# A decoder layer on one core: the shared expert gathered behind the last pass, and the key and value projections in 64-channel chunks

## The edit

The shared expert leaves the passes. The normed input is kept in `base_all` in place of `x2`; behind the cross attention of the last pass a pipeline over the eight entries turns it (`xs`), projects it (`up`), applies ScalarE's Silu and one multiply (`hidden`), projects it down and adds it to `base_all` (`down`). Each `down` waits for the scatters of its entry.

The context and its weights are laid out in chunks of 64 channels, the context in both halves of the 128 rows. Keys and values are computed for two outputs at once: the upper row half feeds one PSUM bank, the lower half another. The second half of the values goes through VectorE's banks and is copied by VectorE (`take_vals`) in slot 0 of the cross attention; it was copied by ScalarE. `choose 1`, the last `moment` and a `split` move into the tail of a pass.

```diff
-        steps.append(("vals", 2))
         for n in range(CROSS_SLOTS):
             steps.append(("cross", n))
             if n == 0:
-                steps.append(("vals", 3))
+                steps += [("vals", 1), ("take_vals", 0)]
             steps.append(("attend", n))
...
+        steps += [("xs", 0), ("xs", 1)] + [("out2", q) for q in range(4)]
+        steps += [("norm2", 0), ("up", 0), ("norm2", 1), ("x2t", 0), ("gate", 0), ("choose", 0), ("up", 1), ("xs", 2),
+                  ("choose", 1), ("place", 0), ("place", 1), ("hidden", 0), ("hidden", 1)]
+        for b in range(2, B):
+            steps += [("up", b), ("down", b - 2)] + [("xs", b + 1)] * (b + 1 < B - 1) + [("hidden", b)]
+        return steps + [("down", B - 2), ("down", B - 1), ("place", 2)]
...
-            ("queries", 0), ("keys", 3), ("queries", 1), ("rest2", 0), ("rest2", 1), ("rest2", 2), ("rest2", 3), ("place", 1), ("silu", 0), ("shared", 1), ("place", 2)]
+            ("queries", 0), ("moment", 1), ("take_moment", 1), ("split", 0), ("queries", 1), ("rest2", 0), ("rest2", 1), ("rest2", 2), ("rest2", 3), ("place", 1), ("place", 2)]
...
-        wkv_s = sb("wkv_s", [CP, 2, 2 * XH * XD])
+        wkv_s = sb("wkv_s", [P, CC, XH * XD])
...
-        ct = sb("ct", [CP, 2, T])
+        ct = sb("ct", [P, CC, T])
...
                 def keys(n):
...
-                    o = a_free("k", n)
+                    o = a_free("k", 2 * n), a_free("k", 2 * n + 1)
                     for c in range(2):
-                        for k in range(2):
-                            mm = pe.matmul(o[:, c * T:(c + 1) * T],
-                                           wkv_s[:, k, (2 * n + c) * P:(2 * n + c + 1) * P], ct[:, k, :],
-                                           start=(k == 0), stop=(k == 1))
-                    mm.then_inc(a_ready, 1)
+                        cols = slice((2 * n + c) * P, (2 * n + c + 1) * P)
+                        for k in range(CC):
+                            for f in range(2):
+                                r = slice(f * XD, (f + 1) * XD)
+                                mm = pe.matmul(o[f][:, c * T:(c + 1) * T], wkv_s[r, k, cols], ct[r, k, :],
+                                               start=(k == 0), stop=(k == CC - 1))
...
+                def shared_hidden(b):
+                    dve.wait_ge(sil_ready, b + 1)
+                    tt(hid[:, b % 2, :], bank[u.a_bank("up", b)][:, T:2 * T], sil[:, b % 2, :], ALU.mult
+                       ).then_inc(a_done, 1)
+
+                def shared_down(b):
+                    dve.wait_ge(scattered, 16 * TT * K * (b + 1))
+                    base = base_all[:, b, :, :].rearrange(flat)
+                    tt(base, ready("down", b)[:, :], base, ALU.add).then_inc(d_done, 1)
```

More of the change, by code:

```diff
@@ L45 @@
 C = 192
-CP = C // 2
+CC = C // XD
 E, K, CAP, I = 32, 4, 256, 128
@@ L55 @@
 RING = 4
-S_STEPS, X_STEPS, N_STEPS, SPLIT_STEPS = 4, 23, 7, 8
+S_STEPS, X_STEPS, N_STEPS, SPLIT_STEPS = 4, 21, 7, 8
 PAIRS, GROUPS = XH // 2, XH // 4
@@ L74, in schedule @@
                  ("take_proj", 0), ("wide1", 0), ("wide1", 1), ("take_proj", 1), ("wide1", 2), ("wide1", 3), ("vproj", 0),
-                 ("rest1", 0), ("rest1", 1), ("rest1", 2), ("rest1", 3)] + [("keys", c) for c in range(4)] +
+                 ("rest1", 0), ("rest1", 1), ("rest1", 2), ("rest1", 3)] + [("keys", c) for c in range(2)] +
                 [("wide2", 0), ("take_v", 0), ("wide2", 1), ("rest2", 0), ("rest2", 1), ("wide2", 2), ("wide2", 3),
@@ L86, in schedule @@
                    17: [("moment", 0), ("take_moment", 0), ("wide2", 0)], 18: [("rest1", 2), ("rest1", 3), ("wide2", 1)],
-                   19: [("moment", 1), ("take_moment", 1), ("split", 0), ("wide2", 2)], 20: [("wide2", 3)]}
[1 row of a table added]
     beside_self = {1: [("out2", 0)], 3: [("out2", 1)], 5: [("out2", 2)], 7: [("out2", 3)], 8: [("norm2", 0)],
-                   10: [("norm2", 1)], 13: [("x2t", 0)], 14: [("shared", 0)], 15: [("gate", 0)], 16: [("choose", 0)],
-                   18: [("choose", 1)]}
-    own = {16: [("keys", 0), ("keys", 1)], 17: [("sums", 0)], 18: [("keys", 2)], 19: [("turn_out", 0)]}
+                   10: [("norm2", 1)], 13: [("x2t", 0)], 15: [("gate", 0)], 16: [("choose", 0)]}
+    own = {16: [("keys", 0)], 17: [("sums", 0)], 18: [("keys", 1)], 19: [("turn_out", 0)]}
     if cross_part:
-        steps.append(("vals", 2))
         for n in range(CROSS_SLOTS):
@@ L100, in schedule @@
             if n == 0:
-                steps.append(("vals", 3))
+                steps += [("vals", 1), ("take_vals", 0)]
             steps.append(("attend", n))
     if not self_part:
-        return steps + [("out2", q) for q in range(4)] + [("norm2", 0), ("norm2", 1), ("x2t", 0), ("gate", 0), ("choose", 0), ("choose", 1),
-                        ("place", 0), ("shared", 0), ("place", 1), ("silu", 0), ("shared", 1), ("place", 2)]
+        steps += [("xs", 0), ("xs", 1)] + [("out2", q) for q in range(4)]
[4 more added lines that the diff above has]
+        return steps + [("down", B - 2), ("down", B - 1), ("place", 2)]
     steps += [("turn_heads", w) for w in range(4)]
@@ L115, in schedule @@
         steps += [k for k in own.get(n, []) if cross_part or k[0] != "keys"]
-    tail = [("vproj", 0), ("outputs", 0), ("take_v", 0), ("out", 0), ("vals", 0), ("norm1", 0), ("vals", 1), ("place", 0),
-            ("queries", 0), ("keys", 3), ("queries", 1), ("rest2", 0), ("rest2", 1), ("rest2", 2), ("rest2", 3), ("place", 1), ("silu", 0), ("shared", 1), ("place", 2)]
-    steps += [k for k in tail if (cross_part if k[0] in ("keys", "place", "silu", "shared") else
-                                  next_part if k[0] in ("vproj", "take_v", "rest2") else True)]
+    tail = [("vproj", 0), ("outputs", 0), ("choose", 1), ("take_v", 0), ("out", 0), ("vals", 0), ("norm1", 0), ("place", 0),
+            ("queries", 0), ("moment", 1), ("take_moment", 1), ("split", 0), ("queries", 1), ("rest2", 0), ("rest2", 1), ("rest2", 2), ("rest2", 3), ("place", 1), ("place", 2)]
+    steps += [k for k in tail if (cross_part if k[0] in ("choose", "place") else
+                                  next_part if k[0] in ("vproj", "take_v", "rest2", "moment", "take_moment", "split") else True)]
     return steps
@@ L162, in plan @@
         elif name == "keys":
-            a.append(("k", n))
+            a += [("k", 2 * n), ("k", 2 * n + 1)]
         elif name == "vals":
-            a.append(("v", n))
+            (d if n else a).extend([("v", 2 * n), ("v", 2 * n + 1)])
         elif name == "queries":
@@ L176, in plan @@
             d.append(("lg",))
[L177 to L180, removed]
+        elif name == "up":
+            a.append(("up", n))
+        elif name in ("xs", "down"):
+            d.append((name, n))
         elif name == "place" and n == 0:
@@ L318, in build @@
                              for w in (v2, kt2, o2))
-        x2 = sb("x2", [P, TT, D])
         x2t = sb("x2t", [P, 2, T])
@@ L331, in build @@
         slot_i = sb("slot_i", [P, TT * K], U32)
-        sge, sgg, sgu, sgr = (o2[:, 0, n * T:(n + 1) * T] for n in range(4))
-        sgh = sb("sgh", [P, T])
+        xst = [x1t] + [mr[:, :, :, :].rearrange("p a n c -> p (a n c)")[:, 0:2 * T].rearrange("p (k t) -> p k t", k=2)]
+        sil, hid = (oo[:, j, 0:2 * T].rearrange("p (s t) -> p s t", s=2) for j in range(TT))
         base_all = sb("base_all", [P, B, TT, D])
@@ L386, in build @@
                                                        sem("chosen_ready"))
-        sgh_ready = sem("sgh_ready")
-        slots_known, scattered, x2_free = sem("slots_known"), sem("scattered"), sem("x2_free")
+        sil_ready = sem("sil_ready")
+        slots_known, scattered, ids_free = sem("slots_known"), sem("scattered"), sem("ids_free")
         owned = sem("owned")
@@ L448, in _ @@
             sp.dma_start(xp[:, :, 1:T + 1], xT[0, :, :].rearrange("(k p) t -> p k t", p=P)).then_inc(xt_loaded, 16)
+            for f in range(2):
+                half = slice(f * XD, (f + 1) * XD)
+                for g in range(2):
+                    sp.dma_start(wkv_s[half, :, g * 256:(g + 1) * 256],
+                                 wkv[:, (2 * g + f) * 256:(2 * g + f + 1) * 256].rearrange("(k p) n -> p k n", p=XD)
+                                 ).then_inc(loaded2, 16)
+                sp.dma_start(wkv_s[half, :, 512:1024],
+                             wkv[:, XH * XD + f * 512:XH * XD + (f + 1) * 512].rearrange("(k p) n -> p k n", p=XD)
+                             ).then_inc(loaded2, 16)
             for dst, src in (
-                (wkv_s[:, :, :], wkv.rearrange("(k p) n -> p k n", p=CP)),
                 (wout_s[:, :, :], wout.rearrange("(k p) n -> p k n", p=P)),
@@ L458, in _ @@
                 sp.dma_start(dst, src).then_inc(loaded2, 16)
-            sp.dma_start(ct[:, :, :], ctxT[0, :, :].rearrange("(k p) t -> p k t", p=CP)).then_inc(ctx_loaded, 16)
+            for f in range(2):
```

(120 more changed lines are left out.)

## What the kernel has to compute

```python
# x: (8, 256, 256) float32, ctx_768: (8, 256, 192) float32
x = layernorm(x + self_attn(x))            # 16 heads of 16, causal, with a learned bias
x = layernorm(x + cross_attn(x, ctx_768))  # 16 heads of 64
x = layernorm(x + moe(x))

# cross_attn, the part at issue:
kv = context @ w_kv                        # (256 x 192) @ (192 x 2048), per batch entry
k, v = split(kv, 2, axis=-1)

# moe: top 4 of 32 experts, plus a shared expert for every token
gu = x @ shared_w_gate_up                  # (2048 x 256) @ (256 x 256)
g, u = split(gu, 2, axis=-1)
shared = (silu(g) * u) @ shared_w_down     # (2048 x 128) @ (128 x 256)
return routed + shared
```

## The kernel as it stood

| | |
|---|---|
| time, median of 3 runs | 1083.82 us (1082.84 to 1086.91) |
| profiled execution | 1083.51 us, span 1081.7 us, mean granted clock 0.947 |
| TensorE matmul (PE) | 939.0 us busy, 87% of the span |
| VectorE (DVE) | 703.1 us, 65% |
| ScalarE (ACT) | 526.5 us, 49% |
| GpSimd (POOL) | 352.8 us, 33% |
| chain that ended last | PE 69%, DVE 12%, POOL 6%, issue 5%, ACT 5%, DMA 3% |
| VectorE copy of a 128x512 bank, L1537 | 679 ns, x128 |
| waits of matmul L723 for ScalarE's `prpt`, 200 to 840 us | 11.1 us in 12 waits |

### One profiled run, no edit

How to read it: one execution, slowest core, us unless ns; L and a number is a source line. 1 busy time by engine, 2 the same in 40 slices (tenths; PEclk the granted TensorE clock), 3 DMA queues, 4 the chain that set the end, 5 groups by cost and what they waited for, 6 DMA issues and landing times.

```text
span 1081.7 us, 18010 instructions
## 1 busy us (share of the span) xinstructions
PE 939.0 (87%) x6227; PEld 671.6 (62%) x6227; DVE 703.1 (65%) x2133; ACT 526.5 (49%) x1589; POOL 352.8 (33%) x361
## 2 busy tenths in 40 slices
PE   3798999999999999999999999999999973999700
PEld 2555676767675767676667666676667652888600
DVE  6467577767777767877687768776865553333267
ACT  1365567356735672667357736763673421223200
POOL 1432004250534143323423151425001405377701
PEclk9779999999999999999999999999999995999955
DMA  9940000010011001000100020001000015689373
GB/s 291 412 189 20 8 2 1 21 47 2 1 35 33 2 2 44 23 2 1 59 9 1 1 66 2 2 1 56 2 1 10 31 53 163 206 286 298 116 280 117
DMA packets 48678, 78.31 MB, mean 72 GB/s; under 512 B 7488, under 2 KB 37504, under 8 KB 48400
## 3 DMA queue, kind: packets, MB, share of 16 engines
q1 hardware_dynamic: 38096, 51.98, 14.7%
q0 software_dynamic: 8192, 16.82, 4.4%
q10 hardware_dynamic: 2304, 8.39, 2.2%
HBM read 41.48 MB, written 35.72 MB: 71 GB/s over the span
## 4 chain that ended last, share of the span: by engine, by line
PE 69%; DVE 12%; POOL 6%; issue 5%; ACT 5%; DMA 3%; ACTq 0%; POOLq 0%; DVEq 0%; SPq 0%
PE bank L723 6%; PE bank L679 5%; PE bank L778 5%; PE bank L767 5%; PE bank L709 5%; PE bank L635 5%; PE bank L738 4%; PE bank L650 4%; POOL by_token L1150 3%; PE bank L627 3%; PE bank L597 2%; PE bank L566 2%; PE bank L618 2%; ACT prpt L970 2%; DVE nm L1374 2%
## 5 line engine op out<-in xcount | busy, mean ns | idle before, releaser
L1095 POOL TENSOR_TENSOR rn<-ss,powers 128x64 f32<-128x64 f32 x8 | 84.6, 10574 | 259.6 <-DVE ss L1281 259.6
L970 ACT ACTIVATE prpt<-bank,nm 128x256 f32<-128x256 f32 x256 | 117.7, 472 | 80.1 <-DVE nm L1374 80.1
L1374 DVE TENSOR_REDUCE nm<-bank 128x2 f32<-128x512 f32 x128 | 82.2, 683 | 58.4 <-PE bank L723 58.4
L961 ACT ACTIVATE prpt<-abnl,nm 128x128 f32<-128x128 f32 (+1 forms) x256 | 113.7, 447 | 4.9 <-DVE nm L1319 4.2
L1319 DVE CUSTOM_DVE_ANT_0 abnl<-abnl,bank,nsgn 128x128 f32<-128x128 f32 (+1 forms) x256 | 95.0, 411 | 0.9 <-issue 0.3
L989 ACT ACTIVATE abnl<-bank 128x384 f32<-128x384 f32 x128 | 62.1, 485 | 59.1 <-PE bank L627 58.8
L723 PE MATMUL bank<-kt,abnl 64*128 64x256 f32 x512 | 72.6, 401 | 13.0 <-ACT prpt L970 12.9
L1537 DVE COPY prpt<-bank 128x512 f32<-128x512 f32 x128 | 81.7, 679 | 0.0
L635 PE MATMUL bank<-cst,prpt 128*128 128x128 f32 x384 | 70.3, 294 | 3.5 <-DVE nm L1319 2.8
L723 PEld LDWEIGHTS bank<-kt,abnl 64*128 64x128 f32 x512 | 45.2, 186 | 45.2 <-ACT prpt L970 36.3
L738 PE MATMUL bank<-cst,prpt 128*128 128x128 f32 x512 | 71.7, 280 | 0.9
(11 more groups left out here) (213 smaller groups left out, 1990.2 us busy)
## 6 DMA issues: line engine op xcount, KB each, us to landing
slots<-zero SPq DMA_DIRECT2D x16, 512.0 KB, 5.8
by_token<-zero SPq DMA_DIRECT2D x16, 512.0 KB, 5.8
prpt<-wgu SPq DMA_DIRECT2D x32, 256.0 KB, 3.3
qks<-wdn SPq DMA_DIRECT2D x32, 128.0 KB, 3.6
abnl<-slots SPq DMA_DIRECT2D x16, 256.0 KB, 3.9
wall_s<-slots SPq DMA_DIRECT2D x16, 256.0 KB, 4.2
prpt<-by_token ACTq DMA_DIRECT2D x8, 512.0 KB, 5.3
xp<-xT SPq DMA_DIRECT2D x8, 256.0 KB, 3.1
```

Source lines behind the costliest of these rows:

```text
L961: ins = nc.scalar.activation(pr[:, h % RING, cols], nl[:, h % RING, cols], ACT.Exp, bias=nm[:, h % RING, j:j + 1], scale=-1.0, accum_out=r ...
L970: ins = nc.scalar.activation(pr[:, h % RING, j * T:(j + 1) * T], o[:, j * T:(j + 1) * T], ACT.Exp, bias=nm2[:, h % RING, j:j + 1], scale=1 ...
L1374: nc.vector.tensor_reduce(nm2[:, h % RING, :], bank[u.a_bank("s", h)][:, :].rearrange("p (j t) -> p j t", j=TT), X, ALU.max, negate=True). ...
```

## A guess before measuring

TensorE was taken to set the pace of the middle passes. 1084 - 10 (chunks) - 2 (lead) - 10 (shared expert) + 2 (end) + 5 (VectorE stall) gave 1069; some 4 given back made 1065 us, between 1052 and 1077.

## Timing with the edit

Run time went down by 1.2%.

The changed kernel takes 1069.03 us, median of four runs (1066.43 to 1073.64), against 1083.33 us before: a ratio of 0.988, 95% interval 0.9855 to 0.9905. It is faster by 14.3 us; 18.8 were forecast. The profiled execution, with a span of 1071.8 us, is the longest of the four.

The account below looks back on a forecast made before the run.

Parts of the forecast that it names:

- the chunks 12 us: Key and value matmuls: 1.4 us less per entry, some 10 us over seven entries, plus 2 us in the lead.
- the shared expert 10 us: Middle passes: six matmuls of 0.25 us each leave every pass, 1.5 us per entry, some 10 us over seven passes.
- 4 given back: Freed ScalarE and VectorE steps of the shared expert, and an expert stage starting with a warm TensorE, give back some 4 us.
- The mechanism of the chunks: Per entry, keys go from 16 matmuls (3.8 us) to 12 pairs (about 3.2), values from 8 (3.8) to 6 (about 3.0).
- Matmul time taken out of a pass comes off the end almost whole: Middle passes: TensorE, nine tenths busy, sets the pace, so removed matmul time should shorten the kernel almost in full.
- The pipeline fits mostly into the hole: Behind the last pass: TensorE waits for the scatters, 2.07 us busy in 10, so the eightfold shared-expert work mostly fits there.
- The first term: At the end: 2 us allowed for turns and copies that get in the way of the expert choice.
- The feared stall of the cross attention: Start of each cross attention: two more VectorE bank copies of 0.68 us stall each pass 0.5 to 1 us, 5 together.
- The lead: Before the passes: keys alone hold the chain for 10.18 us; three quarters of that would save 2 us.

## Afterwards

### Why the forecast held, and which of its steps failed

**The main cause: the chunked projections.** With the key and value projections in 64-row chunks alone the kernel took 1066.83 us, a ratio of 0.9852 to before. With the shared expert moved behind the last pass, in the new order of steps but with the old projections, it took 1088.20 us, a ratio of 1.0043. The whole change, 1069.03 us and 0.988, is not told apart from the chunks alone. The forecast of 1065 us gave the chunks 12 us less 5 for a stall of VectorE, and the shared expert 10 us less 2, with 4 given back. Measured, the chunks brought 16.6 us where 7 were forecast, and the move of the shared expert lost 4.8 us where 12 were to be gained. The forecast came close because these errors cancelled, which is luck.

**The mechanism of the chunks was right, its size half.** Two outputs on two row halves cost one output's time: over the seven passes that do both attentions (from the first to the last `x1t` copy, the copy of the turned norm) the values fell from 52.2 to 39.1 us (three quarters) and the keys from 51.7 to 43.5. With the chunks alone, where the granted clock stayed at 1.00, the keys took 40.1 us. There the passes got 12.5 us shorter (724.9 to 712.4): TensorE was busy 17.5 us less but idle 5.0 us more, with new waits for the normed input (4.7 us) and its turned copy (5.5 us). The lead and the last pass brought 1.0 and 2.2 us more.

**"Matmul time taken out of a pass comes off the end almost whole" was wrong for the shared expert.** Its matmuls were 20.2 us of group time over seven passes (10 forecast). Taken away with the key and value projections left as they were, they moved the last `x1t` copy only from 831.8 to 829.1 us; TensorE's idle time in the passes rose by 5.6 us (24.7 to 30.3), and 8.6 us were lost to a lower clock. In one self-attention slot of each pass, next to which the shared expert's first two matmul groups had stood, TensorE now runs into VectorE's copies of the turned probabilities. It waits there 0.75 us per pass on average (5.2 us over seven, 0.3 before), and in some of the passes the granted clock then fell from full speed to half, 2.4 to 1.2 GHz (0.62, 0.50, 0.50 and 0.67 in four microseconds behind one such wait). Summed as (1 - granted clock) x length, the loss was 6.7 us in four of the seven passes with the whole change, 3.4 us in two of them in another run of the same passes, and none before. Putting matmuls back shows the cause: with four of the six shared-expert matmuls put back into each pass, their results unused, the wait fell to 0.3 us and the clock loss to nothing. The seven passes took 708.0 us with these 13.9 us of matmuls, and 708.1 and 705.0 us in two runs without. A nine tenths busy TensorE told the share of busy time, not what bound that slot. In its old place the shared expert had cost little: with the chunks alone, the shared expert still in the passes, the kernel took 1066.83 us, and with no shared expert and the new order of steps 1061.58 us, some 5 us less. What the new order of `choose 1`, `moment` and `split` does by itself was not run.

**"The pipeline fits mostly into the hole" was a third step that failed.** The forecast allowed 2 us for turns and copies in the way of the last expert choice, and nothing for the hole. The first term was about right: from the last `x1t` copy to the known slots (the slot numbers of the last entry's tokens) it took 65.9 us with the pipeline, and 63.8 and 63.3 us in two runs with the same projections without it. But the hole, from the known slots to the routed experts, was 18.7 us long. The pipeline takes 4.3 us per entry, with a wait of 1.01 us for VectorE's turned copy in each, runs past the end of the hole and delays the first expert. This is seen in TensorE's instructions around the hole (start, length, idle before); before:

```profile
902.20 2.07 PE L814 MATMUL bank<-shdn_s,sgh 128*128 128x256 f32 x4 [3.54 <-DVE sgh L1168]
916.53 2.03 PE L897 MATMUL bank<-cst,abnl 128*128 128x128 f32 x8 [12.25 <-DMA abnl<-slots]
```

and after:

```profile
894.23 1.99 PE L837 MATMUL bank<-mr,shgu_s 128*128 128x256 f32 x8 [1.01 <-DVE mr L1472]
...
898.54 1.99 PE L837 MATMUL bank<-x1t,shgu_s 128*128 128x256 f32 x8 [1.01 <-DVE x1t L1472]
...
907.98 1.07 PE L932 MATMUL bank<-cst,abnl 128*128 128x128 f32 x8 [1.68 <-DVEq L1609]
```

The slots were known 15.6 us earlier (897.8 to 882.2), the experts began only 8.5 us earlier (916.53 to 907.98): 7 us lost. Some 2 us of them came back, as the step from the first expert matmul to the first stored rows took 16.8 us instead of 19.0; from the known slots to these rows the granted clock was 0.99 on average, and 0.72 before. So the first stored rows came 4.9 us later relative to the slots. With the shared expert left out altogether the kernel took 1061.58 us, 7.5 us less than the whole change. In the profiled executions 2.6 us of it lie ahead of the known slots (65.9 to 63.3) and 4.5 us behind them (42.6 to 38.1); the spread of that run, 1059.73 to 1069.67 us, is as wide as the gain.

**The feared stall of the cross attention did not come.** 5 us had been set aside because VectorE copies two more banks there. The idle time before its score matmuls is 12.9 us in seven passes, as before. A cost of like size stood elsewhere: the second half of the values no longer fills the layer norm at the end of a pass, and the turning of the normed input waits 6.5 us over seven passes (0.8 before). With the old projections and their old places under the new order of steps this wait was 0.3 us. Moving the chunked values back was not tried.

**The lead** was forecast to give 2 us; no gain of that size is shown. The keys became 1.8 us shorter (10.18 to 8.4). In the profiled execution of the whole change the context arrived later, and they started 2.4 us later. In three other runs with the same lead they started 0.5, 0.9 and 1.9 us later than before, held up by VectorE and not by the context, and ended at 37.8, 37.9 and 39.0 us. With the old projections they ended at 38.6 us before and at 38.2 us in the run with the shared expert moved.
